# Kernel of two layers on one Trainium2 core: the stages behind the attention loop rewritten, the loop's last rounds ordered by a list

## The chip, the cores and the metric

One core of one Trainium2 chip runs the kernel in float32 (with float32r and bfloat16 in places). The metric is device microseconds of one execution, median of the runs. A change of 1% is about 10 us here. Engine names as in the profile: PE is TensorE (matmuls; PEld its weight loads), DVE VectorE, ACT ScalarE, POOL GpSimd, SP SyncE, which here only issues DMAs.

## What is computed

The input is x, 4 batches of 512 tokens of 128 features. Layer 0 adds to x an attention with sixteen heads of 64 in chunks of 64 keys (behind a gated convolution), and a second small attention with sixteen heads of 8 whose result goes through a norm to a mixture of eight experts. Layer 1 adds a causal attention and a feed-forward block with spikes.

```python
xn = _layernorm(x, axis=-1)
x = x + _L0_attn_ref(xn, ...) + _L0_ffn_ref(xn, ...)
xn = _layernorm(x, axis=-1)
x = x + _L1_attn_ref(xn, WQ, WK, WV) + _L1_ffn_ref(xn, W_fc, W_proj)

# _L0_ffn_ref: x = x + _msa(norm(x)); x = x + _moe_mlp(norm(x)): for each token the one expert of the largest logit
h = gelu(einsum('td,edh->teh', xf, w1)); y = einsum('teh,ehd->ted', h, w2); out = einsum('te,ted->td', one_hot, y)
# _L1_attn_ref: scores = (x @ WQ) (x @ WK)^T / sqrt(128), causal softmax, times x @ WV
# _L1_ffn_ref
h = square(relu(x @ W_fc.T)); y = h @ W_proj.T
def step(mem, _):
    reset = spike_fn(mem - 1.0)
    mem_new = 0.9 * mem + y - reset * 1.0
    return mem_new, spike_fn(mem_new - 1.0)
_, spks = scan(step, 0, None, length=5); return sum(spks, axis=0) / 5
```

## The kernel before

Every engine has its own stream of instructions, and semaphores tie them together. Nothing is scheduled by a compiler: the order on each engine is the order of the code.

**The attention loop.** There are 16 chains (4 batches x 4 groups of heads) of the large attention, A, and 16 of the small one, B. Their work is cut into uses, named by tuples, and one list, ORDER, says in which order every engine meets them; each engine's loop over ORDER does its part of each use. Of chain A: qA and kA are the projections (PE, cast by ACT, low part by DVE: QL, KL), PA a tile of plain scores of which DVE takes the maximum (L1251), mA puts the maxima in a row, SA a tile of exact scores (PE L922 to L928, exponential on ACT L729 into eA), L the sums of eA over chunks (L943), r, cw, TOT, ct, cf, cfh, cfl the chunk factors (ACT, DVE L1260, PE L949, ACT, DVE, ACT, DVE), BC their spreading over keys (PE L987) and product with eA (DVE L1256), VA the product with the values (L976), oA its copy, yA the output projection (L1028) and its sum into acc1 (DVE L1287). The B names are alike; yB (L1021) is summed into acc2. eA is one buffer: SA of the next chain writes a part when VA has read it. PE's tiles SA, PA, PB, SB, BC, qA, kA go round three slots of two PSUM banks; L, TOT, VA and yA share bank 6. ORDER comes from the tables ROUND, AHEAD, PLAN and EXTRA through `sequence()`; EXTRA puts the second norm (N2S statistics, N2N normalising), its transposes ZT, the gate GL, the ranks RK and the scatters SC into the last two rounds. The B chains are done two rounds ahead of the end. For each use `cw` GpSimd also does a product (L605), and for each SC it issues four indirect DMAs that scatter tokens by expert into DRAM (L611).

**Experts.** SyncE loads the sorted tokens in three DMAs (L523), PE transposes them, ACT copies (L778). GpSimd adds acc2 to acc1 (L616). 24 tiles of 128 tokens follow, six rounds of a hardware loop with four each. Each engine that picks an expert reads four registers a round. GpSimd copies the first weights of the tile's expert into one of two buffers w1s (L625), PE multiplies (`hidden`, L1063), ACT does the gelu (L786), PE multiplies with the second weights, addressed by a register (`expert_output`, L1072), and DVE copies out (L1346). SyncE stores every four tiles; when all are stored, GpSimd gathers 16 tiles back by slot (L628).

**Layer 1.** DVE adds each gathered batch to acc1 (L1352) and takes its statistics; behind the fourth comes the norm of all 16 tiles (L1192), then PE's transposes, the values of all batches (L1104), and a hardware loop over the batches: queries and keys (L1110), hidden (L1113), scores (L1122), masking and maxima on DVE (L1372 to L1376), ffn output (L1129), transposed weights (L1141), attention output (L1148), spikes on DVE (L1394 to L1398: three operations a step), their count on GpSimd (L641 to L647), the store by SyncE (L529).

## Time and profile before

| | us |
|---|---|
| three runs | 1045.64, 1036.40, 1042.61 |
| their median | 1042.61 |
| the profiled execution | 1045.16 |
| its span, first to last instruction | 1043.4 |
| busy PE, DVE, ACT, POOL | 856.9, 676.8, 472.2, 188.7 |
| mean granted clock of TensorE | 0.932 of full speed |

The profile is of one execution. Times in its rows are us from the span's start. A row of the timeline names start, duration, engine, line, operation, output<-inputs, shapes, count, and in brackets how long the engine had been idle and what released it. A granted clock of 1.00 is 2.4 GHz, 0.50 is 1.2 GHz, and the values between are mixtures of these two. Busy PE time is modelled, as matmuls are pipelined.

### The profile page before, as it was taken

The numbers are of one execution on the slowest core, as the hardware profiler recorded it, in microseconds if no ns is written. First come the engines' busy times: TensorE is split into PE (matmuls) and PEld (weight loads), VectorE is DVE, ScalarE is ACT, GpSimd is POOL, SyncE is SP. The second block draws the span as 40 slices with busy tenths as digits, with TensorE's granted clock in tenths as the row PEclk, the third lists the DMA queues.
The fourth block names the chain that finished last, engine by engine and source line by source line (L and its number), as shares of the span: only waits on it lengthen the run. The fifth ranks groups of instructions, "written<-read, shape, count | busy, mean of one in ns | idle before, by whom it ended". The sixth has DMA issues, their size and how long they took to land.

```text
span 1043.4 us, 14589 instructions
## 1 busy us (share of the span) xinstructions
PE 856.9 (82%) x5734; PEld 430.0 (41%) x5735; DVE 676.8 (65%) x877; ACT 472.2 (45%) x623; POOL 188.7 (18%) x270
## 2 busy tenths in 40 slices
PE   2787988979999989999899999989869778807882
PEld 2443343424342433424344342434425357805552
DVE  5748859577868687786868778686485311123685
ACT  3355454654554646455464644637332232205451
POOL 6020121110202011020201102000000632260344
PEclk9799999989999999999999999999977888957997
DMA  7150000000000000000000000000050121010000
GB/s 210 66 207 1 18 19 19 18 5 15 16 4 18 2 19 3 17 16 3 19 1 18 11 9 19 2 3 1 3 161 1 41 61 30 20 50 1 10 10 20
DMA packets 29278, 30.39 MB, mean 29 GB/s; under 512 B 6403, under 2 KB 19206, under 8 KB 29222
## 3 DMA queue, kind: packets, MB, share of 16 engines
q1 hardware_dynamic: 19510, 18.62, 5.8%
q0 software_dynamic: 7696, 10.04, 3.7%
q10 hardware_dynamic: 2016, 0.93, 0.4%
q8 instruction: 41, 0.67, 0.3%
q14 instruction: 15, 0.12, 0.0%
HBM read 16.99 MB, written 11.53 MB: 27 GB/s over the span
## 4 chain that ended last, share of the span: by engine, by line
PE 60%; DVE 18%; ACT 9%; DMA 4%; issue 4%; SPq 3%; POOL 2%; ACTq 0%; DVEq 0%; POOLq 0%; PEldq 0%
PE ps L976 6%; PE ps L963 6%; PE ps L943 5%; PE ps L922 4%; DVE maxA L1251 3%; PE ps L987 3%; PE ps L1028 3%; ACT eB L733 3%; DVE eA L1256 3%; PE ps L926 3%; PE ps L924 3%; PE ps L928 3%; PE ps L1063 3%; PE ps L998 3%; PE ps L1010 3%
## 5 line engine op out<-in xcount | busy, mean ns | idle before, releaser
L1247 DVE TENSOR_REDUCE maxB<-ps 128x2 bf16<-128x1024 f32 x128 | 153.3, 1227 | 72.9 <-PE ps L935 72.9
L1251 DVE TENSOR_REDUCE maxA<-ps 128x16 bf16<-128x1024 f32 x128 | 155.7, 1220 | 34.5 <-PE ps L1010 34.4
L1256 DVE TENSOR_TENSOR eA<-eA,ps 128x1024 f32<-128x1024 f32 x128 | 149.7, 1215 | 17.3 <-PE ps L987 17.3
L729 ACT ACTIVATE eA<-ps 128x1024 f32<-128x1024 f32 x128 | 128.1, 1026 | 65.2 <-PE ps L928 56.1
L733 ACT ACTIVATE eB<-ps 128x1024 f32<-128x1024 f32 x128 | 125.2, 1023 | 42.4 <-PE ps L995 40.9
L976 PE MATMUL ps<-eA,v_all 128*32 128x512 f32 x1024 | 123.7, 612 | 1.4 <-DVE eA L1256 1.4
L605 POOL TENSOR_TENSOR cr<-cr,cw 128x512 f32<-128x512 f32 x16 | 20.3, 1270 | 401.9 <-DVE cw L1260 401.9
L751 ACT COPY oA<-ps 128x512 f32<-128x512 f32 x32 | 18.5, 578 | 123.8 <-PE ps L976 123.8
L987 PE MATMUL ps<-cfl,spread 64*128 64x512 f32 x256 | 58.2, 492 | 17.3 <-DVE eA L1256 5.2
L1010 PE MATMUL ps<-KH,QH 64*128 64x512 f32 x256 | 59.0, 474 | 14.2 <-DVE maxA L1251 9.3
L578 POOL DMA_DIRECT2D QB<-q_rows x64 | 33.0, 516 | 201.2 <-ACT eB L733 169.4
L963 PE MATMUL ps<-eB,big 128*32 128x512 f32 x512 | 69.1, 662 | 0.1
L995 PE MATMUL ps<-QBs,KB 64*128 64x512 f32 x256 | 53.5, 453 | 16.9 <-DVE maxA L1251 10.8
L922 PE MATMUL ps<-QH,KH 64*128 64x512 f32 x256 | 63.3, 489 | 2.7 <-DVE maxB L1247 1.1
L943 PE MATMUL ps<-eA,cst 128*32 128x512 f32 x512 | 60.7, 597 | 0.8 <-DVE acc L1287 0.8
L935 PE MATMUL ps<-KB,QB 64*128 64x512 f32 x256 | 58.8, 494 | 1.1 <-DVE maxB L1247 0.6
L976 PEld LDWEIGHTS ps<-eA,v_all 128*32 128x32 f32 x1024 | 28.9, 111 | 67.3 <-issue 57.1
L1010 PEld LDWEIGHTS ps<-KH,QH 64*128 64x128 f32 x256 | 23.7, 189 | 74.2 <-issue 26.4
L926 PE MATMUL ps<-QH,KL 64*128 64x512 f32 x256 | 51.3, 394 | 0.0
L924 PE MATMUL ps<-QL,KH 64*128 64x512 f32 x256 | 51.2, 394 | 0.0
L928 PE MATMUL ps<-MT,selA 64*128 64x512 bf16 x256 | 50.6, 390 | 0.0
L1028 PE MATMUL ps<-woT,oA 128*128 128x128 f32 x256 | 33.3, 285 | 19.0 <-ACT oA L751 19.0
(212 smaller groups left out, 1268.8 us busy)
## 6 DMA issues: line engine op xcount, KB each, us to landing
q_rows<-big SPq DMA_DIRECT2D x12, 256.0 KB, 2.6
k_rows<-big SPq DMA_DIRECT2D x12, 256.0 KB, 2.4
QB<-q_rows POOLq DMA_DIRECT2D x64, 48.0 KB, 2.0
KB<-k_rows POOLq DMA_DIRECT2D x64, 48.0 KB, 2.0
big<-in_L_ffn_w_dram SPq DMA_DIRECT2D x2, 1024.0 KB, 8.0
by_expert<-cw POOLq DMA_DIRECT2D x1, 1536.0 KB, 8.4
eB<-by_expert SPq DMA_DIRECT2D x3, 512.0 KB, 5.5
expert_out<-v_all SPq DMA_DIRECT2D x6, 256.0 KB, 2.3
```

Source lines behind the costliest of these rows:

```text
L729: s.activation(eA[:, 2 * pair:2 * pair + 2, 2 * h + j % 2, :], t, ACT.Exp, scale=SCALE_A).then_inc(s_eA, 1)
L733: s.activation(e, t, ACT.Exp, scale=SCALE_B).then_inc(s_eB, 1)
L922: t.matmul(dst, KH[rows, keys], QH[rows, pair, :], start=True, stop=False)
L926: t.matmul(dst, KL[rows, keys], QH[rows, pair, :], start=False, stop=False)
L943: mm = t.matmul(ps[32 * place:32 * place + 32, 6, :], cst[:, C_SELL + 32 * kt:C_SELL + 32 * kt + 32], eA[:, j, kt, :], start=(kt == 0), st ...
L963: mm = t.matmul(ps[32 * j:32 * j + 32, 7, :], VB[:, kt, j, :], eB[:, j, q, :], start=(kt == 0), stop=(kt == KT - 1))
L976: mm = t.matmul(ps[64 * q + 32 * z:64 * q + 32 * z + 32, 6, :], v_all[:, b * QT + kt, g_idx, 32 * z:32 * z + 32], eA[:, 2 * p + q, kt, :], ...
L987: mm = t.matmul(tile[:, i, :], spread[rows, KT * (2 * i + p) + kt, :], cfl[rows, :], start=True, stop=True)
L1010: mm = t.matmul(tile[:, i, :], QH[rows, h, j * P:(j + 1) * P], KH[rows, :], start=True, stop=True)
L1247: v.tensor_reduce(top[:, h, :, 0:1], t, AX_X, ALU.max).then_inc(s_maxB, 1)
L1251: v.tensor_reduce(top[:, :, NCH * h:NCH * h + NCH], t.rearrange("p i (c k) -> p i c k", c=NCH), AX_X, ALU.max).then_inc(s_maxA, 1)
L1256: v.tensor_tensor(e, e, t, ALU.mult).then_inc(s_wts, 1)
```

## The change

1. The last 223 entries of ORDER, from chain 11's output on, are given by a list (LAST_USES) that has the same uses; the first 31 of them stand as before.
2. acc1 + acc2 goes from GpSimd (one operation) to DVE (four).
3. GpSimd copies the first and the second weights of each tile, into four buffers each. PE, ACT and DVE read no registers, and their expert code is written out; the 24th tile, which no token can reach, is not computed. The stores are of 8, 8, 4 and 4 tiles.
4. The query and key weights are multiplied with each other at the kernel's start, so that scores are (x W) x^T and there is one product a batch for two.
5. Moments, norm, transposes, values and everything else in layer 1 go batch by batch, in an order written by hand for each engine; the reciprocal deviation comes from a logarithm and an exponential on ACT.
6. A spike step on DVE has two operations, which keep mem negated, in four buffers; GpSimd compares, scales by 0.2 and adds.

```diff
+USED_TILES = SLOT_TILES - 1
+W_BUFS = 4
+EXPERT_STORES = ((0, 8), (8, 16), (16, 20), (20, SLOT_TILES))
...
+LAST_USES = [
+    (("yA",), 11), (("SA", 0, 0), 12), (("PB", 3, 1), 14), (("SA", 2, 0), 12), (("SA", 3, 1), 12), (("PB", 0, 1), 14),
...
+    (("SC", 3), 0)]
 ORDER = sequence()
+ORDER = ORDER[:len(ORDER) - len(LAST_USES)] + LAST_USES
...
-        w1s = oA
+        w1s = eAf[:, 2048:4096].rearrange("p (u f) -> p u f", u=W_BUFS)
+        w2s = eAf[:, 4096:6144].rearrange("p (u f) -> p u f", u=W_BUFS)
...
-            with sp.Fori(0, SLOT_TILES // 4) as i:
-                sp.wait_ge(s_yo, i * 4 + 6)
-                sp.dma_start(expert_out.rearrange("(i u p) d -> i p u d", p=P, u=4)[i], yo[:, bass.ds(i * 4, 4), :]).then_inc(s_st, 16)
-            with sp.Fori(0, BATCH) as b:
-                sp.wait_ge(s_fin, b + 2)
-                sp.dma_start(out_v[b], acc1[:, bass.ds(b * QT, QT), :]).then_inc(s_out, 16)
+            rows_out = expert_out.rearrange("(s p) d -> p s d", p=P)
+            for lo, hi in EXPERT_STORES:
+                sp.wait_ge(s_yo, min(hi, USED_TILES))
+                sp.dma_start(rows_out[:, lo:hi, :], yo[:, lo:hi, :]).then_inc(s_st, 16)
...
-            g.tensor_tensor(acc1[:], acc1[:], acc2[:], ALU.add).then_inc(s_sum, 1)
-            pool.wait_ge(s_sc, 16 * NT)
...
+                    g.tensor_copy(w1s[:, u, :], w1e[:, bass.ds(which[u], 1), :].rearrange("p e f -> p (e f)")).then_inc(s_w1s, 1)
+                    pool.wait_ge(s_yf, i * 4 + (u + 1))
+                    g.tensor_copy(w2s[:, u, :], w2e[:, bass.ds(which[u], 1), :, :].rearrange("p e n d -> p (e n d)")).then_inc(s_w2s, 1)
...
-            g.sem_inc(s_fin, 1)
-            with g.Fori(0, BATCH) as b:
-                pool.wait_ge(s_fin, b + 1)
-                for n in range(1, 5):
-                    pool.wait_ge(s_sp, b * 14 + (3 * n + 16))
-                    if n > 1:
-                        pool.wait_ge(s_cnt, b * 5 + (n + 4))
-                    g.tensor_tensor(cnt, spk[0] if n == 1 else cnt, spk[n], ALU.add).then_inc(s_cnt, 1)
-                pool.wait_ge(s_cnt, b * 5 + 9)
-                g.tensor_tensor(cnt, cnt, col(23).broadcast_to([P, SEQ]), ALU.mult).then_inc(s_cnt, 1)
-                pool.wait_ge(s_cnt, b * 5 + 10)
-                pool.wait_ge(s_loa, b * 4 + 8)
-                a = acc1[:, bass.ds(b * QT, QT), :]
+                y = y_spk[b % 2]
+                pool.wait_ge(s_yc, b + 1)
+                if b > 0:
+                    pool.wait_ge(s_fin, b)
+                g.tensor_scalar(cnt, y, 1.0, 0.2, ALU.is_gt, ALU.mult).then_inc(s_cnt, 1)
+                for n in range(4):
+                    pool.wait_ge(s_sp, 8 * b + 2 * n + 2)
+                    if n > 0:
+                        pool.wait_ge(s_cnt, 5 * b + n + 1)
+                    g.tensor_scalar(fire, mem[n], -1.0, 0.2, ALU.is_lt, ALU.mult).then_inc(s_fire, 1)
+                    pool.wait_ge(s_fire, 4 * b + n + 1)
+                    pool.wait_ge(s_cnt, 5 * b + n + 1)
+                    g.tensor_tensor(cnt, cnt, fire, ALU.add).then_inc(s_cnt, 1)
+                pool.wait_ge(s_cnt, 5 * b + 5)
+                pool.wait_ge(s_loa, 4 * b + 4)
+                a = acc1[:, b * QT:(b + 1) * QT, :]
...
+            reciprocal_deviation(0)
+            norm_copy(0)
+            query_copy(0)
+            reciprocal_deviation(1)
+            relu(0, 0)
+            value_copy(0)
+            square(0, 0)
+            relu(0, 1)
+            square(0, 1)
+            for b in range(BATCH - 1):
+                exponential(b, 0)
+                norm_copy(b + 1)
+                for n in range(1, 4):
+                    exponential(b, n)
+                if b == 0:
+                    reciprocal_deviation(2)
+                    reciprocal_deviation(3)
+                ffn_copy(b)
+                query_copy(b + 1)
+                if b < BATCH - 2:
+                    value_copy(b + 1)
+                    weight_copy(b)
+                    relu(b + 1, 0)
+                else:
+                    relu(b + 1, 0)
+                    weight_copy(b)
+                square(b + 1, 0)
+                relu(b + 1, 1)
+                square(b + 1, 1)
+            value_copy(BATCH - 1)
...
+                exponential(BATCH - 1, n)
+            ffn_copy(BATCH - 1)
+            weight_copy(BATCH - 1)
...
+            pe.wait_ge(s_col, 16 * N_COLS)
+            for n in range(2):
+                m = t.transpose(ps[:, 7, n * P:(n + 1) * P], c_w[:, n, :], ident)
+            m.then_inc(s_wct, 1)
+            pe.wait_ge(s_wcc, 1)
+            t.matmul(ps[:, 7, 256:384], cT[:, 0, :], cT[:, 1, :], start=True, stop=True).then_inc(s_wqk, 1)
...
+            pe.wait_ge(s_acA, A_CHAINS)
+            hidden(0)
+            for n in range(1, USED_TILES):
+                hidden(n)
+                expert_output(n - 1)
+            expert_output(USED_TILES - 1)
...
+            def ffn_out(b):
+                pe.wait_ge(s_fs, 2 * b + 2)
+                if 0 < b < BATCH - 1:
+                    pe.wait_ge(s_loa, 4 * b)
...
+            norm_transposes(0)
+            queries(0)
+            ffn_hidden(0, 0)
+            values(0)
+            ffn_hidden(0, 1)
+            for b in range(BATCH - 2):
+                scores(b)
+                norm_transposes(b + 1)
+                ffn_out(b)
+                queries(b + 1)
+                values(b + 1)
+                weight_transposes(b)
+                ffn_hidden(b + 1, 0)
+                attention_out(b)
+                ffn_hidden(b + 1, 1)
+            last = BATCH - 1
+            scores(last - 1)
+            norm_transposes(last)
+            ffn_out(last - 1)
+            queries(last)
+            ffn_hidden(last, 0)
+            weight_transposes(last - 1)
+            ffn_hidden(last, 1)
+            values(last)
+            scores(last)
+            ffn_out(last)
+            attention_out(last - 1)
+            weight_transposes(last)
+            attention_out(last)
...
+                a = acc1[:, b * QT:(b + 1) * QT, :]
+                if b == 0:
+                    dve.wait_ge(s_acA, A_CHAINS)
+                v.tensor_tensor(a, a, acc2[:, b * QT:(b + 1) * QT, :], ALU.add).then_inc(s_sum, 1)
...
+            def spikes(b):
+                y = y_spk[b % 2]
+                dve.wait_ge(s_yc, b + 1)
+                if b > 0:
+                    dve.wait_ge(s_cnt, 5 * b)
+                for n in range(4):
+                    m = 8 * b + 2 * n
+                    if n == 0:
+                        v.scalar_tensor_tensor(tmp, y, -0.9, y, ALU.mult, ALU.subtract).then_inc(s_sp, 1)
+                    else:
+                        dve.wait_ge(s_sp, m)
+                        v.scalar_tensor_tensor(tmp, mem[n - 1], 0.9, y, ALU.mult, ALU.subtract).then_inc(s_sp, 1)
+                    dve.wait_ge(s_sp, m + 1)
+                    if n == 0:
+                        v.scalar_tensor_tensor(mem[0], y, 1.0, tmp, ALU.is_gt, ALU.add).then_inc(s_sp, 1)
+                    else:
+                        v.scalar_tensor_tensor(mem[n], mem[n - 1], -1.0, tmp, ALU.is_lt, ALU.add).then_inc(s_sp, 1)
+
+            def add_attention(b):
+                k = COLUMNS[b % 2]
+                dve.wait_ge(s_le, 4 * b + 4)
+                v.reciprocal(small[:, k + 12:k + 16], small[:, k + 4:k + 8]).then_inc(s_lr, 1)
+                dve.wait_ge(s_lr, b + 1)
+                dve.wait_ge(s_lo, b + 1)
+                for q in range(QT):
+                    a = acc1[:, b * QT + q, :]
+                    v.scalar_tensor_tensor(a, ps[:, out_bank(b), q * P:(q + 1) * P], small[:, k + 12 + q:k + 13 + q], a, ALU.mult,
+                                           ALU.add).then_inc(s_loa, 1)
+
+            batch_moments(0)
+            batch_normalise(0)
+            batch_moments(1)
+            batch_normalise(1)
+            mask(0)
+            batch_moments(2)
+            batch_moments(3)
+            batch_normalise(2)
+            spikes(0)
+            batch_normalise(3)
+            add_attention(0)
+            mask(1)
+            spikes(1)
+            add_attention(1)
+            mask(2)
+            spikes(2)
+            mask(3)
+            add_attention(2)
+            spikes(3)
+            add_attention(3)
```

How the lists move instructions. GpSimd, the end of the loop (cr<-cr,cw is the product at a use `cw`, of chains 13 to 15; by_expert<-eB,slot a scatter of 128 tokens). Before:

```order
L586 COPY big<-big 128x16x8
L605 TENSOR_TENSOR cr<-cr,cw 128x512 x2
L611 DMA by_expert<-eB,slot 3072x128 x8
L605 TENSOR_TENSOR cr<-cr,cw 128x512
L611 DMA by_expert<-eB,slot 3072x128 x8
L616 TENSOR_TENSOR acc<-acc 128x2048
```

and after:

```order
L653 COPY big<-big 128x16x8
L672 TENSOR_TENSOR cr<-cr,cw 128x512 x2
L678 DMA by_expert<-eB,slot 3072x128 x4
L672 TENSOR_TENSOR cr<-cr,cw 128x512
L678 DMA by_expert<-eB,slot 3072x128 x12
```

Four scatters, where there were eight, stand ahead of chain 15's product, and twelve behind it.

DVE, around the second norm (acc<-acc,ps is the sum of chain B's output, maxA a maximum of scores PA, everything on stat and small belongs to the norm, eB<-acc,small is its normalising). Before:

```order
L1266 TENSOR_TENSOR QL<-ps,QH 128x1024
L1269 TENSOR_TENSOR KL<-ps,KH 128x512
L1167 BN_STATS stat<-acc 128x6 x16
L1176 TENSOR_TENSOR small<-stat 128x16
L1177 TENSOR_TENSOR small<-stat 128x16
L1179 TENSOR_TENSOR small<-stat 128x16
L1180 SCALAR_TENSOR_TENSOR small<-small 128x16
L1181 SCALAR_TENSOR_TENSOR small<-small 128x16
L1182 TENSOR_SCALAR small<-small 128x16
L1251 TENSOR_REDUCE maxA<-ps 128x2x8 x2
L1187 RECIPROCAL small<-small 128x16
L1192 TENSOR_SCALAR eB<-acc,small 128x128 x4
```

and after:

```order
L1467 TENSOR_TENSOR acc<-acc,ps 128x512
L1341 BN_STATS stat<-acc 128x6 x16
L1350 TENSOR_TENSOR small<-stat 128x16
L1351 TENSOR_TENSOR small<-stat 128x16
L1353 TENSOR_TENSOR small<-stat 128x16
L1354 SCALAR_TENSOR_TENSOR small<-small 128x16
L1355 SCALAR_TENSOR_TENSOR small<-small 128x16
L1356 TENSOR_SCALAR small<-small 128x16
L1361 RECIPROCAL small<-small 128x16
L1366 TENSOR_SCALAR eB<-acc,small 128x128 x8
L1443 TENSOR_TENSOR KL<-ps,KH 128x512
L1440 TENSOR_TENSOR QL<-ps,QH 128x1024
```

In the order before, the statistics stand behind QL and KL of chain 15 and the normalisations between its maxima; in the changed one the statistics and eight of the sixteen normalisations come ahead of KL and QL.

PE, the last chain (the first row belongs to its scores; L943 or L1076 are the chunk sums, L949 or L1082 TOT, L1028 or L1161 an output yA, L987 or L1120 BC, L976 or L1109 VA). Before:

```order
L928 MATMUL ps<-MT,selA 128x512 x2
L1028 MATMUL ps<-woT,oA 128x128 x8
L943 MATMUL ps<-eA,cst 32x512 x16
L949 MATMUL ps<-cw,cst 128x512
L987 MATMUL ps<-cfl,spread 128x512 x8
L976 MATMUL ps<-eA,v_all 32x512 x8
```

and after:

```order
L1061 MATMUL ps<-MT,selA 128x512 x2
L1076 MATMUL ps<-eA,cst 32x512 x16
L1082 MATMUL ps<-cw,cst 128x512
L1161 MATMUL ps<-woT,oA 128x128 x8
L1120 MATMUL ps<-cfl,spread 128x512 x8
L1109 MATMUL ps<-eA,v_all 32x512 x8
```

Chain 14's output stood ahead of chain 15's sums and stands behind TOT.

## Rows read from the trace of the kernel before

**Rows 1.** Windows: stretch, length, busy us of PE, PEld, DVE, ACT, POOL; clock; DMA, GB/s
```profile
758.00:810.00 52.00, 42.03 (x251) 20.34 (x252) 37.07 (x81) 14.15 (x21) 1.26 (x1) 0.77 0.26 81
...
969.00:987.50 18.50, 14.88 (x82) 10.43 (x82) 14.84 (x32) 9.17 (x16) 7.97 (x6) 1.00 0.05 14
...
980.10:984.10 4.00, 3.31 (x30) 3.12 (x28) 3.61 (x12) 1.90 (x7) 3.55 (x3) 1.00 0.00 0
```

**Rows 2.** The chain that ended last, in order of time: start us, us, what
```profile
749.04 0.72 PE ps L922 x2
...
757.34 1.09 PE ps L1021 x8
...
815.52 3.69 PE ps L943 x32
...
820.52 0.70 DVE cw L1260
...
826.12 0.81 PE ps L987 x2
...
869.21 0.89 PE ps L1063 x8
...
872.12 1.61 issue
...
941.01 1.13 DVE eA L1192 x4
```

**Rows 3.** Timeline, 832 to 913 us, rows of POOL, SP and PE
```profile
832.21 0.97 POOL L611 DMA_INDIRECT by_expert<-eB,slot  x1 [0.30 <-issue]
...
834.47 1.95 SPq L523 DMA_DIRECT2D eB<-by_expert  x3
...
844.27 4.51 POOL L616 TENSOR_TENSOR acc<-acc 128x2048 f32<-128x2048 f32 x1 [11.09 <-DVE acc L1287]
...
851.01 3.78 PE L1063 MATMUL ps<-v_all,oA 128*128 x16 [5.00 <-issue]
...
870.27 0.62 POOL L625 COPY oA<-big 128x512 f32 x1 [1.17 <-PE ps L1063]
...
911.67 1.15 PE L1072 MATMUL ps<-big,ct 128*128 x8
```

**Rows 4.** The page's DMA issues: KB each, us to landing
```profile
eB<-by_expert SPq DMA_DIRECT2D x3, 512.0 KB, 5.5
```

**Rows 5.** Timeline, gathers: first issue, first and last batch's sum
```profile
916.02 1.01 POOL L628 DMA_INDIRECT hT<-expert_out,slot  x1 [8.41 <-DMA expert_out<-v_all]
...
922.36 0.72 DVE L1352 TENSOR_TENSOR acc<-acc,hT 128x512 f32<-128x512 f32 x1 [9.09 <-DMA hT<-expert_out,slot]
...
937.85 0.69 DVE L1352 TENSOR_TENSOR acc<-acc,hT 128x512 f32<-128x512 f32 x1 [3.94 <-DMA hT<-expert_out,slot]
```

**Rows 6.** Timeline, layer 1, rows of DVE and PE
```profile
971.66 1.13 DVE L1392 SCALAR_TENSOR_TENSOR acc<-ps,small,acc 128x128 f32 x4 [1.72 <-PE ps L1148]
...
979.57 3.84 PE L1129 MATMUL ps<-wpjT,big 128*128 128x128 f32 x32 [0.84 <-ACT big L805]
...
991.56 3.60 PE L1113 MATMUL ps<-eA,wfcT 128*128 x8
```

**Rows 7.** Timeline, POOL and DVE side by side, 16 us and 974 us
```profile
16.31 1.48 POOL L589 DMA_DIRECT2D by_expert<-cw  x1
...
16.58 1.18 DVE L1182 TENSOR_SCALAR small<-small 128x16 f32<-128x16 f32 x1
...
974.48 0.68 DVE L1394 SCALAR_TENSOR_TENSOR v_all<-v_all 128x512 f32<-128x512 f32 x1
...
974.73 1.56 POOL L641 TENSOR_TENSOR big<-big,v_all 128x512 f32<-128x512 f32 x1 [3.53 <-DVE v_all L1398]
...
975.20 1.64 DVE L1396 TENSOR_TENSOR v_all<-v_all 128x512 f32<-128x512 f32 x1
```

**Rows 8.** Timeline, POOL's last operation
```profile
1038.52 1.26 POOL L647 TENSOR_TENSOR acc<-acc,big 128x512 f32 x1 [0.28 <-POOL big L643]
```

More of the change, by code:

```diff
@@ L615, in _ @@
             pool.wait_ge(s_acA, A_CHAINS)
[L616 to L617 removed]
             pool.wait_ge(s_we, 16 * 4)
             pool.wait_ge(s_es, 1)
+            for _ in range(W_BUFS):
+                g.sem_inc(s_hf, 1)
+                g.sem_inc(s_yf, 1)
             with g.Fori(0, SLOT_TILES // 4) as i:
@@ L1357, in _ @@
-            layer_norm(3, acc1, yn, ())
-            for _ in range(4):
-                v.sem_inc(s_loa, 1)
-            for _ in range(14):
-                v.sem_inc(s_sp, 1)
-            for _ in range(5):
-                v.sem_inc(s_cnt, 1)
-            v.sem_inc(s_yc, 1)
-            LX, LL = 0, 4
-            with dve.Fori(0, BATCH) as b:
+                statistics(acc1, range(QT * b, QT * b + QT))
+                dve.wait_ge(s_stat, 3 * NT + QT * b + QT)
+                v.tensor_tensor(mean, of[:, :, 1], of[:, :, 4], ALU.add).then_inc(s_chain, 1)
```

296 lines of the change are left out of this document (158 added, 138 removed), and 37 rows, old and new, of the table LAST_USES.

## The prediction

> **What bounds the kernel now.** I read the table of windows first, then the chain of waits in order of time from 740 us on, then the timelines of GpSimd (POOL), VectorE (DVE) and TensorE (PE) behind the loop. The kernel has one span in four parts. The attention loop runs to 844.1 us, where the last sum into acc1 frees GpSimd [rows 3]. The expert stage runs from there to the first gather at 916.0 [rows 5]. The gathers and the norm follow, and then layer 1, whose last GpSimd addition ends at 1039.8; the output store ends the span at 1043.4 [rows 8]. The reader is to see four things.
>
> In the loop's end PE is not full. In 758 to 810 it is busy 42.0 of 52 us at a mean granted clock of 0.77 [rows 1], a mixture of 1.2 and 2.4 GHz, which is 32.4 us of full-speed work; DVE is busy 37.1 of them, with the second norm, the maxima of the last chain and the routing, and PE waits for it.
>
> The expert stage is PE in short bursts: 0.89 us for a group of four matmuls, two groups a tile, and 1.6 us of nothing at each of six register loads [rows 2].
>
> The gathers, from 916.0 to the last sum at 937.85, and the norm to 941.0 run with PE idle [rows 2, 5]. In layer 1 every batch takes 18.5 us with PE busy 14.9 [rows 1], because DVE's spike chain ties its ends together.
>
> **The loop's list.** PE's work is the same, so only waits can go. Three moves count. (a) Ahead of chain 14's scores, which start at 749.0 [rows 2], PE no longer does two value groups and the sum of chain 13 (about 5.7 us), and does the short yB earlier (1.1): 4.6 us less, of which I take 3, since some waits stay. So the scores start at a = 746.0. (b) The second norm's statistics and its first eight normalisations now stand beside those scores (8.3 us for eight tiles [rows 2]) and not behind them. Of DVE's 37.1 us in 758 to 810 [rows 1], about 6.6 go there (3.2 of statistics, 1.1 of small ones, 2.3 for eight normalisations at the 0.28 of [rows 2]), 0.7 (yB) goes ahead, 1.9 (QL, KL) are done by a + 16.7 at the end of PE's 13.7 us of scores, values and projections; 0.7 for chain 13's sum comes in. That leaves about 29 us: DVE is through at a + 45.7 = 791.7. One value group (1.9) and seven score tiles (7.3) and their handovers (0.4) give 801.3. (c) Chain 14's output sum leaves the path ahead of the chunk sums: 3.7 us of sums [rows 2] end at 805.0; from their end to the first product tile it is 826.1 - 819.2 = 6.9 as now [rows 2], then 18.0 to the end as now (844.1 - 826.1). That gives 829.9. PE still starves behind a + 14 and its clock will be low there as it is now; where halved pieces stand on the path I add 3 us. Loop's end: 832.9, a gain of 11.2. Bounds: if every wait and all slow clock of 758 to 810 went, the gain would be 52 - 32.4 = 20; if DVE binds just as now, 0, and a list that delays a buffer could lose 5.
>
> **From the loop's end to the first expert matmul**, now 6.9 us (844.1 to 851.0 [rows 3]). The 4.5 us sum leaves GpSimd, but the scatters take its place. Before, GpSimd has 8 of its 16 scatters ahead of its last factor product; in the changed order it has 4, so 12 stand behind it. DVE's product of the weights, which frees that factor product, ends 22.9 us ahead of the loop's end (821.2 [rows 2] to 844.1). Behind it are 1.3 us of GpSimd's product (the price of its addition [rows 8]) and 12 scatters of 1.27 (0.97 and 0.30 between [rows 3]), 15.3 us; the last ends 6.3 us ahead of the loop's end. From there to SyncE's loads it is 1.3 us (833.2 to 834.5 [rows 3]); the three are issued in 2.0 and land 5.5 later [rows 3, 4]. So the sorted tokens are there 2.5 us behind the loop's end, and two groups of transposes and their copies (an estimate of 2.5, of the 6.9 that now hold six groups) are left: 5.0 us. First expert matmul: 837.9. Were the scatters early, it would be 4.
>
> **Experts**, now 61.8 us (851.0 to 912.8 [rows 3]) for 24 tiles; the change leaves the last, never used, out and has no register loads on PE. 23 tiles x 2 x 0.89 = 41.0, and 2.6 for the start at half clock (sixteen instructions took 3.8 us at 851.0 [rows 3]; eight take 0.89 at speed): 43.6. GpSimd's two copies a tile take 0.62 each [rows 3], 28.5 for 46, and six register loads of at most 1.6: 38, so they hide, by 5 us. If a copy cost 1.26, the price of a two-input operation [rows 8], GpSimd would bind with 67 us: this is the bound above, 23 us more. Below, nothing beats 41. Expert end 881.5, then 3.2 as now to the first gather (912.8 [rows 3] to 916.0 [rows 5]): 884.7. I call it t.
>
> **Layer 1's start.** Batch 0's rows are there at t + 6.3 as now [rows 5], and instead of waiting for all four batches its norm begins. From data to normalising it is 3.2 us (937.85 to 941.0 [rows 2, 5]): t + 9.5. Four normalisations take 1.1 [rows 2], but they run beside gathers. A tensor-scalar of 16 elements took 1.18 us while GpSimd issued a DMA, and it ended when that did [rows 7]; a gather's issue takes about 1.0 us [rows 5]. I add 3 (0 to 4): t + 13.6. PE's transposes, query, hidden (3.6 at speed [rows 6], half of it at half clock), values and scores with their copies take, by an estimate, 12.1 (8 to 15): t + 25.7. The mask's tail is 1.7, the moments of batches 2 and 3 are 4.8, rest and normalisation 1.7: the first spikes start at t + 33.9.
>
> **The spikes.** DVE has 8 operations a batch in the place of 14, each 0.68 [rows 7], 5.5 us in all. But all eight read two tensors of SBUF, and GpSimd now has ten operations a batch where it had six. What they do to each other is in [rows 7]: a DVE addition that takes 0.69 alone, issued at 975.20 into a GpSimd addition, took 1.64 and ended 0.55 behind it; and GpSimd's took 1.56 instead of 1.26 [rows 8], having been issued into a DVE scalar-tensor-tensor. So one waits for the other's whole instruction, and I let them alternate. The page SBUF — State Buffer of the Trainium skill, Who interferes with whom, states this as an exclusive lock, taken by a DVE instruction with two SBUF inputs against a GpSimd one that reads SBUF; by that rule, too, all eight are held up, and the trace agrees with 1.64 against 0.69.
>
> GpSimd's compare-and-scale is not in this trace. It lies between a copy, 0.62 [rows 3], and a two-input sum, 1.26 [rows 8]; I take 0.8, nearer the copy, as it too has one input. (By the Trainium skill's GPSIMD Engine Reference, Performance versus the Vector engine, a simple loop over 512 elements takes 0.77 us; no run here shows it.) During the spikes: 8 x 0.6 + 4 x 0.8 + 2 x 1.15 = 10.3, say 10.5. Then the four attention sums and the reciprocal, 1.3 [rows 6], which free the PSUM bank for the next ffn output, 3.8 [rows 6], then the exponentials' end and its copy, 1.0: a round of 16.6, with the mask (3.6 of DVE in 4.0 [rows 1]) beside the ffn output. PE needs about 15.4 (14.9 [rows 1], less a query product, plus transposes and values). Round 0 has batch 3's normalisation in it, 1.1 + 3 of waits: 20.7. Spikes start at t + 33.9, 54.6, 71.2, 87.8. The last need 9.7, and GpSimd has 4.6 left (two sums, a compare, the addition): t + 102.1 = 986.8, where it was 123.8 behind t.
>
> **Sum.** Loop 844.1 to 832.9; to the experts 6.9 to 5.0; experts 61.8 to 43.6; first gather 3.2 both times; from it to GpSimd's end 123.8 to 102.1. Store 3.6 as now [rows 8]: a span of 990.4; the profiled execution takes 1.8 us beside its span, so 992.2 against 1045.2, 53.0 less. That execution is 2.6 above the median of 1042.6, so the median comes to 990. Two transposes, one matmul and two short copies are new at the kernel's start; they fall into PE's wait for DVE's first two norms: 0, at most 1.
>
> **Rivals.** 1. No lock for scalar-tensor-tensor: spikes 5.5, PE binds with about 16, normalisations don't wait. Starts at t + 30.9, 46, 62, 78.7, GpSimd ends at t + 90.9: 979. For it: no row shows such an instruction that waited. Against: the one that ran made GpSimd wait. 2. The list gains nothing: PE's low clock and DVE eat it, or another buffer is late: 990 + 11 = 1001. 3. GpSimd is dearer: compare-and-scale 1.26 instead of 0.8 adds 4 x 0.46 to each of four rounds, and 0.5 behind: 998; copies of 0.9 in the expert stage (41 and 10 of loads) add 7: 1005. 4. Slower than before: GpSimd's copies ahead of each tile's second product. The stage would have to grow from 43.6 by 53 + 10 to lose over 1%, to 107: 2.3 us for each of 46 copies with the six loads in it; from there it decides. Each copy of 0.62 would have to wait for DVE by some 1.5 us, and DVE has one short copy out of PSUM a tile. It would give 1053 and more.
>
> **Chances.** Forecast 0.5 (985 to 996); rival 1 0.2; rival 2 0.14; rival 3 0.14; rival 4 0.01; 0.01 for a change that does something else and ends level. The range: from 974 (rival 1 with half of the loop's further gain) to 1008 (rivals 2 and 3 together). One per cent is 10 us, about what a measurement of this kernel tells from no change: faster 0.98, within 0.01, slower 0.01.
>
> **What would show it.** Right: the loop's last sum near 833 us; SyncE's loads of sorted tokens starting some 3 us ahead of it, PE idle behind it; expert matmuls some 44 us long without gaps; spike operations of DVE at 0.68 alternating with ones of 1.3 to 1.6; a layer 1 round of 16 to 17 us. Wrong: spikes that never exceed 0.7; GpSimd's copies at 0.9 or more and PE waiting for them; a loop that ends behind 840 or ahead of 825; compare-and-scale above 1.0.

## The result and the profile after the change

The changed kernel takes 997.1 us (median of four runs, 991.9 to 1001.7) against 1044.1 in the same measurement: a ratio of 0.956, 95% interval 0.948 to 0.964, so 47 us less by the medians. The forecast was 990, range 974 to 1008. The profiled execution, the slowest of the four, took 1001.7 us with a span of 999.8, and its steps can be set beside the forecast's, whose span was 990.4. The sum is 9.4 off, and the terms differ by more than that, in both directions:

| Step (profiled execution) | before | forecast | after |
|---|---|---|---|
| chain 11's sum, the last that both orders do alike | 657.1 | 657.1 | 663.3 |
| from there to the loop's end | 187.0 | 175.8 | 181.1 |
| loop's end to first expert matmul | 6.9 | 5.0 | 4.2 |
| expert stage | 61.8 | 43.6 | 41.6 |
| to first gather | 3.2 | 3.2 | 2.9 |
| first gather to first spikes | 123.8, this and the next | 33.9 | 30.8 |
| first spikes to GpSimd's last operation | (in the row above) | 68.2 | 72.4 |
| to the span's end | 3.6 | 3.6 | 3.7 |

The loop first. The windows of before and of after start at chain 11's sum and are cut at chain 14's first score tile and at the first chunk sum of chain 15; columns as in [rows 1].

```profile
657.10:749.04 91.94, 83.67 (x586) 35.66 (x586) 64.36 (x62) 47.85 (x58) 2.84 (x3) 0.97 0.01 2
749.04:815.52 66.48, 55.73 (x357) 29.54 (x357) 39.05 (x84) 25.04 (x32) 5.21 (x5) 0.81 0.21 67
815.52:844.12 28.60, 20.20 (x139) 8.09 (x140) 12.05 (x12) 5.86 (x9) 13.56 (x14) 0.82 0.30 86
```

```profile
663.25:754.01 90.76, 81.49 (x546) 35.77 (x546) 64.69 (x63) 47.16 (x57) 2.85 (x3) 0.94 0.01 2
754.01:814.99 60.98, 54.98 (x382) 30.61 (x381) 37.97 (x83) 23.59 (x32) 5.28 (x5) 0.89 0.24 74
814.99:844.30 29.31, 22.25 (x156) 10.75 (x154) 12.74 (x13) 7.43 (x11) 12.95 (x13) 0.88 0.25 71
```

The reader is to see that nearly all of the gain is in the second row: 66.5 us become 61.0, because PE's idle time there falls from 10.8 to 6.0 (length less busy). Its busy time hardly falls, from 55.7 to 55.0, and PE is now busy nine tenths of the stretch. The loop still ends at 844.3 as before, since the same six microseconds were lost ahead of it, by the time of chain 11's sum.

What holds the changed order up in that stretch, and behind it, stands in the timelines of PE and DVE:

```profile
785.15 6.99 PE L1173 MATMUL ps<-gw,eB 128*128 128x8 f32 x32 [0.33 <-DVE eA L1430]
...
814.99 3.64 PE L1076 MATMUL ps<-eA,cst 128*32 128x512 f32 x32
820.74 1.72 PE L1082 MATMUL ps<-cw,cst 128*128 128x512 f32 x2 [2.10 <-DVE cw L1434]
823.89 3.78 PE L1161 MATMUL ps<-woT,oA 128*128 128x128 f32 x16 [1.44 <-ACT ct L792]
```

```profile
792.18 0.29 DVE L1476 TENSOR_TENSOR lg<-ps,gb 128x128 f32<-128x128 f32 x1 [4.82 <-PE ps L1173]
...
828.32 4.61 DVE L1430 TENSOR_TENSOR eA<-eA,ps 128x1024 f32<-128x1024 f32 x4
...
843.61 0.69 DVE L1461 TENSOR_TENSOR acc<-acc,ps 128x512 f32<-128x512 f32 x1 [5.51 <-PE ps L1161]
```

The gate's product takes 6.99 us, and DVE, which I had called the bound here, waits 4.82 for it. The output product of chain 14 takes 3.78 where sixteen matmuls of the same form take 2.02 at 841.55. Both run at the lower clock, as the windows of the two and of the product at 841.55 show (the column behind POOL's is the granted clock):

```profile
785.15:792.15 7.00, 7.00 (x34) 6.97 (x34) 2.21 (x2) 0.00 (x0) 0.00 (x0) 0.50 0.01 2
823.89:827.60 3.71, 3.71 (x16) 3.49 (x16) 1.43 (x2) 0.62 (x1) 2.80 (x4) 0.50 0.11 39
841.55:843.57 2.02, 2.02 (x18) 2.02 (x19) 0.00 (x0) 1.15 (x1) 0.00 (x0) 1.00 1.18 307
```

Before, the gate's product had a granted clock of 0.82 and took 4.35; in another execution of the changed kernel (experiment 5) it took 5.08. PE had been idle for 1.06, 0.32 and 0.33 us shortly ahead of the gate's product, and for 2.10 and 1.44 ahead of the output product; that this is what lowered the clock is not shown.

The hand-over to the experts, timelines of POOL, SP and PE, to set beside [rows 3]:

```profile
836.25 0.97 POOL L678 DMA_INDIRECT by_expert<-eB,slot  x1 [0.30 <-issue]
...
838.51 2.15 SPq L589 DMA_DIRECT2D eB<-by_expert  x3
...
846.29 1.09 PE L1215 MATMUL ps<-cst,eB 128*128 128x128 f32 x8 [0.67 <-DMA eB<-by_expert]
848.48 2.05 PE L1197 MATMUL ps<-v_all,eA 128*128 128x128 f32 x16 [1.10 <-ACT v_all L853]
850.42 1.13 PE L1208 MATMUL ps<-eA,cw 128*128 128x128 f32 x8
851.39 1.06 PE L1197 MATMUL ps<-v_all,eA 128*128 128x128 f32 x8
852.28 1.06 PE L1208 MATMUL ps<-eA,ct 128*128 128x128 f32 x8
```

The last of the scatters that stand behind GpSimd's last product ends at 837.2, SyncE starts to load 5.8 us ahead of the loop's end, and PE waits 0.67 for the landing. Behind 850 the groups follow each other every 0.89 us without a gap.

Layer 1, one round of GpSimd and of DVE (beside [rows 6, 7]):

```profile
942.52 2.18 POOL L706 TENSOR_SCALAR big<-v_all 128x512 f32<-128x512 f32 x1 [0.16 <-POOL acc L718]
944.66 1.92 POOL L711 TENSOR_SCALAR big<-v_all 128x512 f32<-128x512 f32 x1
946.67 1.73 POOL L714 TENSOR_TENSOR big<-big 128x512 f32<-128x512 f32 x1
948.56 2.17 POOL L711 TENSOR_SCALAR big<-v_all 128x512 f32<-128x512 f32 x1 [0.16 <-POOL big L714]
...
959.03 1.27 POOL L718 TENSOR_TENSOR acc<-acc,big 128x512 f32<-128x512 f32 x1
960.46 2.18 POOL L706 TENSOR_SCALAR big<-v_all 128x512 f32<-128x512 f32 x1 [0.16 <-POOL acc L718]
```

```profile
941.12 1.78 DVE L1566 SCALAR_TENSOR_TENSOR v_all<-v_all 128x512 f32<-128x512 f32 x1 [3.87 <-POOL big L714]
942.94 0.98 DVE L1572 SCALAR_TENSOR_TENSOR v_all<-v_all 128x512 f32<-128x512 f32 x1
943.96 0.69 DVE L1569 SCALAR_TENSOR_TENSOR v_all<-v_all 128x512 f32<-128x512 f32 x1
...
947.31 1.65 DVE L1569 SCALAR_TENSOR_TENSOR v_all<-v_all 128x512 f32<-128x512 f32 x1
...
959.06 1.79 DVE L1566 SCALAR_TENSOR_TENSOR v_all<-v_all 128x512 f32<-128x512 f32 x1 [4.16 <-POOL big L714]
```

GpSimd never rests: from 942.52 to 960.46 it is one chain of 17.94 us, and DVE idles about 4 us ahead of the spikes of batches 1 to 3 until GpSimd has counted the batch before (it may not overwrite the membranes earlier). A comparison with scaling takes 1.92 us alone and 2.17 beside DVE, which lies above both of my bounds.

### The profile page after: what moved, and what is told of

Its sections match the earlier page's. It is cut to its first block, busy times and chain, and to the rows that moved or that the text cites. A ratio compares the mean times of both kernels' runs of the same rounds, so it can differ in the third digit from the quotient of the medians.

```text
span 999.8 us, 14010 instructions
## 1 busy us (share of the span) xinstructions
PE 848.0 (85%) x5714; PEld 427.8 (43%) x5714; DVE 674.5 (67%) x873; ACT 470.2 (47%) x630; POOL 233.0 (23%) x309
## 4 chain that ended last, share of the span: by engine, by line
PE 60%; DVE 13%; POOL 8%; ACT 8%; DMA 5%; SPq 3%; issue 2%; POOLq 0%; DVEq 0%; ACTq 0%
PE ps L1096 7%; PE ps L1109 6%; PE ps L1076 5%; PE ps L1055 4%; DVE maxA L1425 4%; PE ps L1120 3%; PE ps L1161 3%; POOL big L711 3%; PE ps L1061 3%; PE ps L1057 3%; PE ps L1059 3%; PE ps L1143 3%; DVE eA L1430 3%; ACT eB L808 3%; PE ps L1131 3%; DMA big<-big 2%
## 5 line engine op out<-in xcount | busy, mean ns | idle before, releaser
L1109 PE MATMUL ps<-eA,v_all 128*32 128x512 f32 x1024 | 120.4, 597 | 3.1 <-DVE eA L1430 2.9
L1120 PE MATMUL ps<-cfl,spread 64*128 64x512 f32 x256 | 59.8, 502 | 14.9 <-DVE eA L1430 6.0
L1128 PE MATMUL ps<-QBs,KB 64*128 64x512 f32 x256 | 55.0, 461 | 18.4 <-DVE maxA L1425 12.2
L1076 PE MATMUL ps<-eA,cst 128*32 128x512 f32 x512 | 60.5, 597 | 0.0
L1109 PEld LDWEIGHTS ps<-eA,v_all 128*32 128x32 f32 x1024 | 28.2, 109 | 65.1 <-issue 54.4
L1161 PE MATMUL ps<-woT,oA 128*128 128x128 f32 x256 | 38.7, 314 | 17.7 <-ACT oA L826 16.3
L1143 PEld LDWEIGHTS ps<-KH,QH 64*128 64x128 f32 x256 | 23.4, 186 | 70.5 <-issue 28.4
```

Source lines behind the costliest of these rows:

```text
L1076: mm = t.matmul(ps[32 * place:32 * place + 32, 6, :], cst[:, C_SELL + 32 * kt:C_SELL + 32 * kt + 32], eA[:, j, kt, :], start=(kt == 0), st ...
L1109: mm = t.matmul(ps[64 * q + 32 * z:64 * q + 32 * z + 32, 6, :], v_all[:, b * QT + kt, g_idx, 32 * z:32 * z + 32], eA[:, 2 * p + q, kt, :], ...
L1120: mm = t.matmul(tile[:, i, :], spread[rows, KT * (2 * i + p) + kt, :], cfl[rows, :], start=True, stop=True)
L1143: mm = t.matmul(tile[:, i, :], QH[rows, h, j * P:(j + 1) * P], KH[rows, :], start=True, stop=True)
```

## The experiments

Two questions: what is the list worth, and what binds layer 1?

**1. The stages behind the loop alone.** The line that puts the list in place is left out.

```
-ORDER = ORDER[:len(ORDER) - len(LAST_USES)] + LAST_USES
```

> The changed kernel with the generated order in its loop, so the stages behind the loop alone. Theory (the list gained nothing, its loop ended at 844.3 us where it was 844.1): the loop ends within 2 us of 844, and the time is that of the changed kernel within 3 us. Rival (the list did gain its 11 us and something else, the lower granted clock of that execution, ate them): 8 to 13 us slower than the changed kernel, loop end behind 850 at the changed kernel's clock. Second question, the scatters: with 8 of 16 ahead of the last factor product the sorted tokens should land 3 to 4 us earlier against the loop's end, so the first expert matmul comes 3 to 4 us after it instead of 4.2.

1004.1 us (ratio 0.963, 0.955 to 0.970). In the profile, loop's end 849.4, which is 183.6 behind chain 11's sum; first expert matmul 3.9 behind the loop's end. From the loop's end to the span's end it is 156.0 us, as in the changed kernel (155.5) and 43.3 less than before (199.3). Between the two profiled spans lie 43.6 us (1043.4 and 999.8), so the stages behind the loop carry nearly all of them. How much of that each change to these stages gave was not tried one by one; the table of steps is what is known of it. The time is 7 us above the changed kernel's 997.1 of another chip, between theory (3) and rival (8 to 13), so it does not say how much the list gained.

**2. The list alone**, put into the kernel before.

```
+ORDER = ORDER[:len(ORDER) - len(LAST_USES)] + LAST_USES
```

> The kernel before with the list for its last four rounds and nothing else. Theory: the loop's last sums end near 844 as before, the old end behind it unchanged: within 3 us of the kernel before (a GpSimd sum of 4.5 us now finds 12 scatters near it, so perhaps 1 to 3 us slower). Rival: 8 to 11 us faster.

1039.2 us against 1042.4 (ratio 0.997, 0.993 to 1.001). Not told apart from nothing by the time, yet the trace shows 178.0 us from chain 11's sum to the loop's end against 187.0. My theory of the unchanged 844 falls: the loop ended at 834.4. Two things stand between those 9 us and the 3 of the time: from the loop's end to the first expert matmul it is 8.3 us in place of 6.9, and the profiled execution (1032.7) was the second fastest of ten, so this one trace flatters the list. From here on I counted from chain 11's sum.

**3. and 4. What makes GpSimd's comparison dear, and what binds once it is gone.**

```
-g.tensor_scalar(fire, mem[n], -1.0, 0.2, ALU.is_lt, ALU.mult)
+g.tensor_scalar(fire, mem[n], -1.0, None, ALU.is_lt)
```

> The changed kernel with GpSimd's five comparisons a batch without their second operation, the scaling by 0.2, which is left out of the computation (spike counts five times as large). Two theories of the 1.92 us of a comparison on GpSimd: if each of the two operations costs its own pass, it falls to 0.9 to 1.3 us and a round of layer 1 from 17.95 to 14.5 to 16.7 us; if the comparison itself is dear, it stays at 1.7 or more and the round above 17.

```profile
951.00 1.49 POOL L711 TENSOR_SCALAR big<-v_all 128x512 f32<-128x512 f32 x1 [0.16 <-POOL big L714]
```

The comparison takes 1.49 alone (1.73 to 1.77 beside DVE), GpSimd's rounds are 15.9 us behind a first one of 16.3, and the one execution took 995.6 us. Neither theory is met in full: the round is as the first has it, the comparison (1.49) lies between the two. The second operation costs 0.43, the first 1.49.

```
-g.tensor_scalar(fire, mem[n], ...)
-g.tensor_tensor(cnt, cnt, fire, ALU.add)
+g.tensor_tensor(cnt, cnt, mem[n], ALU.add)
```

> The changed kernel with four of GpSimd's five comparisons a batch left out of the computation; it adds the membrane values to the count in place of the spikes. Theory (GpSimd alone binds layer 1; the next bound is what I had taken for the bound, DVE's spikes, four sums, ffn output and copy): GpSimd works about 10 us a batch, the round falls from 17.95 to 15.5 to 16.8 us and the time by 7 to 12 us. Rival (DVE's waits for the lock follow any GpSimd work, or PE binds as well at 17.5): the round stays above 17.3.

Rounds of 14.9 and 15.2 us behind a first one of 18.4; from the first spikes to GpSimd's end 60.9 us in place of 72.4. The one execution took 987.5 us. GpSimd was the bound. The next one is below my 16.6 us, and below the 15.5 that I expected here at the least; DVE now waits for ScalarE's copy of the ffn output ahead of the spikes of batches 1 and 2 (2.56 and 1.00 us).

**5. to 8. One chip: the changed kernel again, four entries of the list moved, and two lighter ways to count.**

> The changed kernel itself, unedited, as the ground for the other three on the same chip. Expected: 992 to 1002 us; from chain 11's sum to the loop's end about 179 us (178.0 to 181.1 in the four executions with the list so far, against 187.0 and 183.6 in the two with the generated order); a layer 1 round of 17.95 us.

1000.2 us (996.2 to 1002.5); 179.6 us from chain 11's sum to the loop's end; a round of 17.9.

```
 (("BC", 0, 1), 15), (("yA",), 14), ...      behind the third factor tile
 (("BC", 2, 0), 14), (("GL",), 0), ...
 (("SC", 0), 0), (("SC", 1), 0), (("SC", 2), 0), ...
```

> The changed kernel with four entries of the list moved: chain 14's output product and sum behind the third factor tile of chain 15 (in the list: ahead of all eight), the gate's product behind a fourth factor tile of chain 14, and the second and third group of scatters straight behind the first. Theory (the list gives back part of its gain where TensorE does chain 14's output product between the chunk sums and the first factor tile): from the end of the chunk sums (818.7) to DVE's first product with a factor tile (828.3) it falls from 9.6 to 7 to 8 us, the loop ends 1.5 to 3 us earlier counted from chain 11's sum; with 4 scatters instead of 12 behind the last factor product the first expert matmul comes 3.3 to 4 us after the loop's end instead of 4.2. Together 2 to 4 us. Rival (DVE and the low clock bind whatever the order): within 1 us of the changed kernel in that stretch. The gate's move is worth between -1 and 2 us.

997.6 us (ratio to before 0.956, 0.952 to 0.961, where the control has 0.959, 0.954 to 0.963): not told apart. The trace speaks: 182.1 us from chain 11's sum, more than in any of the ten traces with the unedited list (table below). These are PE and DVE behind the chunk sums:

```profile
813.52 3.64 PE L1076 MATMUL ps<-eA,cst 128*32 128x512 f32 x32
...
825.03 1.65 PE L1120 MATMUL ps<-cfl,spread 64*128 64x512 f32 x6 [3.69 <-DVE cfl L1452]
826.62 3.38 PE L1161 MATMUL ps<-woT,oA 128*128 128x128 f32 x16
829.92 0.50 PE L1120 MATMUL ps<-cfl,spread 64*128 64x512 f32 x2
```

```profile
825.87 3.48 DVE L1430 TENSOR_TENSOR eA<-eA,ps 128x1024 f32<-128x1024 f32 x3 [0.98 <-PE ps L1120]
830.03 0.69 DVE L1461 TENSOR_TENSOR acc<-acc,ps 128x512 f32<-128x512 f32 x1 [0.68 <-PE ps L1161]
830.64 1.21 DVE L1430 TENSOR_TENSOR eA<-eA,ps 128x1024 f32<-128x1024 f32 x1
833.17 3.48 DVE L1430 TENSOR_TENSOR eA<-eA,ps 128x1024 f32<-128x1024 f32 x3 [1.32 <-PE ps L1120]
```

The first factor product does come earlier: 8.7 us behind the end of the sums (825.87 - 817.16) where it was 9.7. But the output product now stands among the factor tiles, still 3.4 us long, and DVE waits 0.68 for it and 1.32 for the factor tile behind: sums to loop's end is 30.7 us against 28.3 in the control and 27.1 to 29.3 in the traces with the unedited list. The theory (1.5 to 3 us earlier) falls, and so does the rival (within 1 us): from chain 11's sum it is 2.5 us more than in the control. The list had put the product in the better place of the two. The other moves are not to blame: up to the first chunk sum, where the gate's move acts, it is 151.3 us, the list's mean, and experiment 9, which moves only the scatters, has 28.4 behind it. The scatters did as expected: first expert matmul 3.9 us behind the loop's end, against 5.5 in the control.

```
 GpSimd: g.tensor_scalar(cnt, y, 1.0, None, ALU.is_gt); g.tensor_scalar(fire, mem[n], -1.0, None, ALU.is_lt)
 DVE, ahead of the next spikes:
+v.scalar_tensor_tensor(a, cnt.rearrange(...), 0.2, a, ALU.mult, ALU.add)
```

> The changed kernel with one-operation comparisons on GpSimd (1.49 to 1.77 us in the run before), the scaling by 0.2 and the last addition of a batch in one scalar-tensor-tensor on DVE, ahead of the next batch's spikes; GpSimd's own last addition goes. Same result. Theory (GpSimd binds the round): 5 x 1.6 + 4 x 1.4 + handovers 1.0 = 14.6 us of GpSimd a round, so another engine binds at 15 and the round falls from 17.95 to 15 to 15.8; from the first spikes to the end of the last addition 72.4 falls to 60 to 63 us, the time by 9 to 12. Rival (the scaled addition waits for GpSimd's last count and stands at the head of DVE's spikes, so the chain from DVE to GpSimd and back stays closed): the round stays at 16 or above, and the time falls by less than 8.

990.2 us (985.2 to 995.1), 10 less than the control. Rounds 16.4, 15.4, 15.4; from the first spikes to the last addition 62.6 us. Theory met, but for a first round of 16.4: DVE's waiting for the count remains (9.1 us in three waits, the longest 5.9).

```
 GpSimd: g.tensor_tensor(cnt, mem[0], mem[1], ALU.add); g.tensor_tensor(cnt, cnt, mem[2], ALU.add)
 DVE: fire = (mem3 < -1) + mem3; fire += 4.9 y; fire += 0.1 cnt; a += 0.2 fire
```

> The changed kernel without comparisons on GpSimd: a spike is membrane less intermediate value, so the sum of the first four spikes is mem3 + 0.1 (mem0 + mem1 + mem2) + 4.9 y; GpSimd adds mem0 + mem1 + mem2 (2 additions a batch in place of 10 operations), DVE does four scalar-tensor-tensors more. Same result but for rounding. Theory: GpSimd is off the path, DVE works 12 x 0.69 + 3.6 + 1.3 + 2 waits of 0.95 = 15.1 a round and PE about 15: a round of 15.2 to 16; the last batch's end no longer waits for ten GpSimd operations: from the first spikes to the last addition 58 to 61 us instead of 72.4, the time 11 to 15 us lower. Rival (twelve operations make DVE the bound, with waits of its own): round above 16.5, gain below 9.

989.5 us (984.3 to 994.7), 10.7 less. Rounds 17.6, 16.4, 15.4, a little above the other, but the last batch is done 11.8 us after its first spikes in place of 15.4; 61.2 us in all. The first two rounds, the sum and the time just miss what I expected (rounds of 15.2 to 16, 58 to 61 in all, 11 to 15 us of time), and the first round is the rival's (above 16.5). The two gain in different places.

**9. and 10. Both together, and the same with the generated order**, on one chip. Light counting for batches 0 to 2, the sum of membranes for the last, scatters early.

> The changed kernel with the light counting of the run with the scaling on DVE for batches 0 to 2, the sum of membranes for batch 3 alone, and the second and third group of scatters straight behind the first (no other entry moved). Same result but for rounding. Theory: the rounds are 16.4, 15.4 and 15.4 us as measured there, the last batch from its first spikes to its last addition 11.8 us as in the run with the membranes, 59 from the first spikes to the end in place of 72; the first expert matmul comes 3.9 us behind the loop's end, 1 to 1.5 less than the control. Together 13 to 14.5 us under the changed kernel: 985 to 988 on a chip where that takes 1000. Rival (the last batch's gain is lost since GpSimd ends batch 2 late): 61 us or more and 988 to 991.

> The same as the kernel beside it on this chip, with the generated order in the loop in place of the list, so what the list is worth, with an interval. Theory, from eight traces with the list (178.0 to 181.5 us from chain 11's sum to the loop's end, without the one whose entries were moved) and two without (187.0, 183.6): 4 to 8 us slower than its neighbour. Rival 1, my prediction of the list: 11 us slower. Rival 2, the list gains nothing: within 2 us.

986.2 us (977.0 to 993.3; ratio 0.945, 0.939 to 0.950) and 990.2 (982.8 to 996.5; 0.948, 0.944 to 0.953). The first is the fastest kernel of the study, 14 us under the control's 1000.2 of another chip: 58.9 us from the first spikes to the last addition (59 expected), expert matmul 3.9 behind the loop's end. The list's worth by time is 4.0 us, with intervals that overlap. By the traces, one execution of each kernel, it is plainer:

| | chain 11's sum to the first chunk sum | to the loop's end |
|---|---|---|
| generated order, 3 traces | 158.4, 155.0, 156.8 | 187.0, 183.6, 185.4 |
| list, 10 traces | 149.5 to 152.2, mean 151.3 | 178.0 to 181.5, mean 179.8 |
| list with moved entries | 151.3 | 182.1 |

The two groups don't overlap. By their means the list is worth 5.5 us, half of my 11.2, and all of it ahead of the chunk sums. The time bears out a worth of that size, but does not fix it: 3.2 us in experiment 2, 4.0 here.

**11. The price of DVE's spikes with GpSimd silent.**

```
-g.tensor_scalar(...) x5, g.tensor_tensor(cnt, cnt, fire, ALU.add) x4
+g.sem_inc(s_cnt, 1) x5
```

(The two waits that the removed work had implied are written out on DVE and ScalarE.)

> The changed kernel without any counting on GpSimd in layer 1: comparisons and additions of spikes are left out of the computation, only the last addition of a batch stays. What DVE's spike operations cost when GpSimd is silent. Theory (one waits for the other): all eight take 0.68 to 0.69, the spikes of a batch 5.8 us in place of 7.3 to 8.8, the round 14.5 to 15.2, bound by PE's 15 us. Rival (they are slow of themselves, by their operands): 0.98 and more stay.

Of DVE's 32 spike operations 31 take 0.68 or 0.69 (three of them here), the spikes of a batch 5.8 us:

```profile
937.84 0.69 DVE L1564 SCALAR_TENSOR_TENSOR v_all<-v_all 128x512 f32<-128x512 f32 x1
938.57 0.69 DVE L1561 SCALAR_TENSOR_TENSOR v_all<-v_all 128x512 f32<-128x512 f32 x1
939.29 0.69 DVE L1566 SCALAR_TENSOR_TENSOR v_all<-v_all 128x512 f32<-128x512 f32 x1
```

The one that takes longer meets the only GpSimd operation that is left, the last addition of a batch (POOL's row, then DVE's):

```profile
967.23 1.64 POOL L708 TENSOR_TENSOR acc<-acc,big 128x512 f32<-128x512 f32 x1 [21.39 <-DVE acc L1576]
967.78 1.64 DVE L1564 SCALAR_TENSOR_TENSOR v_all<-v_all 128x512 f32<-128x512 f32 x1
```

Rounds 13.2, 14.7 and 15.3; the one execution took 981.7 us. So the waiting is for GpSimd. With this order on the other engines and no counting at all it is 52.4 us from the first spikes to the end; the ninth kernel, which counts, needs 58.9.

**12. Comparison or form?**

```
-g.tensor_scalar(cnt, y, 1.0, 0.2, ALU.is_gt, ALU.mult)
+g.tensor_scalar(cnt, y, 0.2, None, ALU.mult)
-g.tensor_scalar(fire, mem[n], -1.0, 0.2, ALU.is_lt, ALU.mult)
+g.tensor_scalar(fire, mem[n], 0.2, 1.0, ALU.mult, ALU.add)
```

> The changed kernel with GpSimd's comparisons replaced by multiplications (one operation on y, a multiplication and an addition on each membrane), so spikes are left out of the computation: is it the comparison that makes the instruction dear, or the tensor-scalar form? Theory: the form; one operation takes 1.49 alone as the one-operation comparison did, two take 1.92, and the round stays at 17.5 to 18. Rival (the comparison): below 1.2 for either, and a round below 16.5.

```profile
953.57 0.87 POOL L711 TENSOR_SCALAR big<-v_all 128x512 f32<-128x512 f32 x1 [0.16 <-POOL big L714]
954.51 1.59 POOL L714 TENSOR_TENSOR big<-big 128x512 f32<-128x512 f32 x1
956.27 0.62 POOL L711 TENSOR_SCALAR big<-v_all 128x512 f32<-128x512 f32 x1 [0.16 <-POOL big L714]
...
960.95 1.99 POOL L706 TENSOR_SCALAR big<-v_all 128x512 f32<-128x512 f32 x1 [1.37 <-ACT v_all L900]
```

My theory of the form falls for two operations: a multiplication with an addition takes 0.62 alone, exactly a copy's price, on the same tile on which comparison and multiplication take 1.92. For one it seems to hold: a lone multiplication, tried on y and beside DVE's first spikes only, takes 1.74 to 2.05, as the lone comparison does there (1.74 to 2.06). So the dear forms are the comparison and, as far as tried, the single operation; why, these runs don't show. With GpSimd so light the rounds are 18.6, 14.8 and 15.2, those of experiment 4; the one execution took 996.4 us.

## Why the prediction came out as it did, step by step

**The loop's list: mechanism right, size half.** (a) failed: I had chain 14's scores 3 us earlier. Counted from chain 11's sum they start at 90.8 where it was 91.9, and in the control at 92.7. PE does spend 2.2 us less there (81.5 for 83.7), but at a granted clock of 0.94 for 0.97, and it idles 9.3 us for 8.3. (b) failed in part: from those scores to the chunk sums I had 55.3 us (746.0 to 801.3), 58.3 with the 3 for slow clock, and it took 61.0, and 58.6 in the control. I had taken DVE's remaining work, laid end to end, for the bound. The trace shows PE full: it is busy 55.0 of 61.0 us, 6.99 of them in the gate's product, for 4.82 of which DVE is idle. The 3 us for a low clock were too few: 55.0 us at a mean granted clock of 0.89 are 48.9 at full speed, so by this estimate the slow clock took 6. (c) held in its sum: from the first chunk sum to the loop's end my 28.6 (3.7, 6.9 and 18.0) met 29.3, and 27.1 to 29.3 in the other executions with the list. In its parts it did not: from the end of the sums to the first factor tile it is 9.0 (818.63 to 827.61) for my 6.9, as chain 14's output product, which I had not priced, now stands there, and 16.7 for my 18.0 behind that. Experiment 6 shows that one place further back it costs more.

**Ahead of the list.** The forecast had what is new at the kernel's start at 0 to 1 us. The changed kernel reaches chain 11's sum 6.2 us later. The order of instructions is the same from the first score tile on, whose first maxima start at the same time (50.2 for 50.7). The twelve executions with the rebuilt stages and kernel start have this sum at 660.6 to 667.4, the two with the old ones at 656.5 and 657.1. Most of it goes with PE's clock. The first output sum of chain A comes 3.75 us later (138.08 for 134.33), at a granted clock of 0.92 from 50 us on where it was 1.00. Of the nine chains that follow from 250 us on, those at a granted clock of 1.00 take 44.7 to 44.8 us (in the changed kernel one took 45.3 and one 45.7), those at 0.96 or 0.97 take 46.0 to 47.3; two were of the slower kind before, four in the changed kernel and five in experiments 5 and 9. That this comes from the five instructions added at the start was not tried. It is as large as the list's gain, and it is why the profiled loop ends where it ended before.

**Hand-over and experts: right, each a little better.** 4.2 for 5.0 us; PE waits for the sorted tokens as said. In other executions with this list it is 3.9 to 7.6 (in experiment 3 PE waits 1.78 and 0.71 for the tokens). The scatters hang on DVE's product of the weights and not on the loop's end; in the four traces with more of them ahead of that product (experiments 1, 6, 9 and 10) it was 3.9 each time. Expert stage 41.6 for 43.6: the slow start that I had added did not come (the first sixteen instructions took 2.05, where they had taken 3.8). That is the luck of this execution: in experiment 8 they took 3.62 and the stage 43.1. GpSimd's copies take 0.61 to 0.62 and hide, so rival 4 and half of rival 3 have nothing to show.

**Layer 1's start: one term was nothing.** Batch 0 is normalised at t + 9.5 as forecast, but the 3 us for normalisations that wait for gather issues are zero:

```profile
902.46 1.11 DVE L1366 TENSOR_SCALAR eA<-acc,small 128x128 f32<-128x128 f32 x4 [0.59 <-ACT small L867]
```

Four took 1.11 and 1.12 with GpSimd issuing gathers beside them (892.97 to 912.75), and 1.11 at 922.68 without. What [rows 7] shows for 16 elements out of `small` at 16.6 us did not carry over.

**The spikes: near the right total, from wrong pieces.** I had DVE's spikes at 10.5 us a batch, GpSimd's comparison at 0.8 and a round of 16.6 tied by spikes, sums and the ffn output. Measured: DVE's spikes 7.3 to 8.9, the comparison 1.92 to 2.49, and a round of 17.9 that is GpSimd alone. The four rounds were 17.4, 17.9, 18.0 and 19.1 us (the last to GpSimd's end) where I had 20.7, 16.6, 16.6 and 14.3, so the 4.2 us between the sums hide 3.3 too much in the first round and 7.5 too little behind it.

The step that failed is "it lies between a copy, 0.62, and a two-input sum, 1.26": the two nearest rows did not bound it. It made GpSimd's ten operations 16.9 us a round where my prices give 10.3 (5 x 0.8 and 5 x 1.26). Rival 3 had the right mechanism with a price too low.

On the waiting, the alternation holds for additions: an operation of DVE's that meets one takes 1.64 to 1.79, with GpSimd silent 0.69, and 1.64 again for the only one that meets an addition there (experiment 11). It does not hold for GpSimd's one-input comparisons: DVE's operations beside them take 0.69 to 1.14. By the rule that the prediction cites from the Trainium skill (SBUF — State Buffer, Who interferes with whom) every GpSimd instruction that reads SBUF should have held DVE up for its whole length; the rows show 0.98 for one issued into a comparison of 2.18, and the measurement decides. The 0.77 us that the Trainium skill's GPSIMD Engine Reference (Performance versus the Vector engine) gives for a tight loop over 512 elements is a little above the 0.62 of a copy or a multiplication with addition here, and far below the 1.92.

Two marks that the prediction set for being wrong came in: a loop that ends behind 840, and a comparison above 1.0. The sum came within its range all the same, and that is in part luck: 6.2 us ahead of the list, 5.3 of the list and 4.2 of GpSimd stood against 0.8, 2.0, 0.3 and 3.1 gained on the way, 9.4 in all. Rival 1 is half right, for comparisons but not for additions; rival 2 is half right too.

## What to carry to other kernels

Two rows near a missing one are no bounds for it when they are other operations: on GpSimd, time the very instruction, or count with a form whose price the trace shows. Where work is taken from one engine's chain and given to another, add up the receiving engine's whole round, ten operations here, before deciding who binds. And compare two orders from the last point that both reach alike, not from the start of the span: 6 us lost ahead of it hid the whole gain of the list.
